# Scan tables by DMA, one wide dt step and a GpSimd product in a two-direction selective scan

### Which function is being tuned?

```python
def _selective_scan(u, dt, A, B, C, D):          # u, dt: (b, 384, 114); B, C: (b, 16, 114)
    def step(h, inp):
        u_t, dt_t, B_t, C_t = inp
        dA = jnp.exp(dt_t[..., None] * A)
        h = h * dA + dt_t[..., None] * B_t[:, None, :] * u_t[..., None]
        y = jnp.einsum('bdn,bn->bd', h, C_t)
        return (h, y)
    ...
    return y + u * D[None, :, None]

def _one_direction(xz, conv_w, conv_b, x_proj_w, dt_w, dt_b, A_log, D):
    ...
    xc = silu(causal_depthwise_conv(xin, conv_w, conv_b))
    x_dbl = einsum('bdl,cd->bcl', xc, x_proj_w)  # 12 rows for dt, 16 of B, 16 of C
    dt = softplus(einsum('brl,dr->bdl', dt_r, dt_w) + dt_b[None, :, None])
    y = _selective_scan(xc, dt, -exp(A_log), Bm, Cm, D)
    return y * silu(z)
```

### What does the change do?

Direction 1 alone is changed. The table of B for group 0 is still spread by GpSimd, at block 5. For groups 1 to 3 a zeroed tensor of 128 x 1,824 floats is written to DRAM, the values of B are written onto its diagonals by two DMAs of 57 partitions x 32 floats, and each group's table of 128 x 456 floats (228 KB) is loaded. All of these and the two loads of C (456 and 1,368 KB) are issued by the same engine in the order shown. VectorE computes dt of all three channel blocks in one instruction after unit 17 instead of one each after units 19, 21 and 23, and then dtu of channel block 0; GpSimd computes dtu of the other two in one instruction. The transposes of dtu are at blocks 9, 10, 11 instead of 10, 11, 12, with one of their banks changed; gate projections are at 12 and 15 instead of 9 and 11; fillers are 6, 16 and 4 at blocks 8, 9, 10 instead of 6 and 6 at 8 and 11.

```diff
--- before.py
+++ after.py
@@ -26,6 +26,7 @@
 STATES = 4
 GROUPS = NS // STATES
 UNIT = STATES * T
+IMG = T // 2 * B * STATES
 PERDIR = GROUPS * DK
 BLOCKS = 2 * PERDIR
 UNITS = 2 * BLOCKS
@@ -47,17 +48,16 @@
 
 
 
-PE_AT = {'var': 8, 'gate': (9, 11), 'x_proj': 5, 'dt_proj': 6, 'dt_last': 7, 'dtu': (10, 11, 12), 'skip': (15, 20)}
-ACT_AT = {'var': 9, 'gate': (11, 15), 'silu': 5, 'rows': 6, 'first': 7, 'exp': 8, 'log': 9, 'turned': (11, 13, 14), 'dx': (11, 15), 'woutc': 15}
-DVE_AT = {'s1': (15, 16), 's2': 17, 'dt': (19, 21, 23)}
-POOL_AT = (5, 6, 11, 15)
-SPREAD0 = (0, 2, 4)
+PE_AT = {'var': 8, 'gate': (12, 15), 'x_proj': 5, 'dt_proj': 6, 'dt_last': 7, 'dtu': (9, 10, 11), 'skip': (15, 20)}
+ACT_AT = {'var': 9, 'gate': (14, 17), 'silu': 5, 'rows': 6, 'first': 7, 'exp': 8, 'log': 9, 'turned': (11, 12, 13), 'dx': (14, 15), 'woutc': 15}
+DVE_AT = {'s1': (15, 16), 's2': 17}
+SPREAD0, SPREAD1 = (0, 2, 4), 5
 SOFT = ((0, 1), (1, DK))
 STEPS = len(SOFT)
 LAST_FILL = 2
 END_FILL = 1
 PRO_FILL = (2, 1, 0, 2, 2, 2)
-LOOP_FILL = {8: 6, 11: 6}
+LOOP_FILL = {8: 6, 9: 16, 10: 4}
 CONV_PE = 2
 XC_ORDER = (0, 2, 1)
 CONV_POOL = 2
@@ -66,7 +66,7 @@
 
 
 def fusion_block(nc, pat_in, wtok_in, c96_in, txt_in, win_in, c128_in, wdt_in, wout_in, wqk_in, wv_in, wp_in, wg2_in,
-                 qc_in, mask_in, back_in, out, c_rows):
+                 qc_in, mask_in, back_in, out, c_rows, d_img):
     ctx = ExitStack()
     with ctx:
         def sb(name, shape, dtype=F32):
@@ -107,6 +107,7 @@
         one = sb("one", [128, 1])
         warm = sb("warm", [128, 512], BF16)
         minus = sb("minus", [128, 128], BF16)
+        blank = sb("blank", [128, HALF * B * STATES])
         eye = sb("eye", [128, HALF])
         negA = sb("negA", [128, 2, DK, NS])
         D0 = sb("D0", [128, GROUPS * B * STATES * HALF])
@@ -196,6 +197,11 @@
 
             return k // 2 + 1 if k < TURNED else TURNED // 2 + k - TURNED + 1
 
+        def img_diagonal(h):
+
+            row = GROUPS * IMG
+            return bass.AP(d_img.tensor, 64 * h * row, [[row + 1, HALF], [HALF, GROUPS * B * STATES]])
+
         def lanes(x):
 
             return x.rearrange("p (h c) -> p h c", c=HALF)
@@ -225,7 +231,7 @@
 
         def turned_bank(i):
 
-            return bank(PREP, 128, B * 128, 256 * (i % 2))
+            return bank((PREP, TURN, PREP)[i], 128, B * 128, 256 * (i // 2))
 
         def scaled_input(d, i):
 
@@ -246,7 +252,7 @@
 
         names = ("val0 val1 head att01 att2 mask_bias rstdS masked sc1 lnA lnO conv00 conv01 ld_pat ld_wtok0 ld_wtok1 ld_96 "
                  "ld_txt ld_win ld_winz ld_128 ld_wdt ld_wout ld_tail const zero_col ones cen tap warm minus eye "
-                 "patch tok mean cenM cenA sqA varA varT lnT rstdT rstdA inp xinc conv conv2 diagc0 diagc1 cv1 xcs xp rows0 rows1 "
+                 "blank img cells d1_1 d1_2 d1_3 patch tok mean cenM cenA sqA varA varT lnT rstdT rstdA inp xinc conv conv2 diagc0 diagc1 cv1 xcs xp rows0 rows1 "
                  "c_out c_in0 c_in1 c_in2 c_in3 negA0 negA bt bT0 bT1 D0 D1 turn dT0 dT1 dT2 dTd dx skip "
                  "attz dtp xabs xexp xlog w s1 s2 dtv dtuv bu bu_half dA hs hc hc_last ysum ysum_last yturn tail yg0 yg1 ygT back0 back1 zp zs "
                  "opc cenO sqO varO rstdO xnO qke g1e glp gm1 gm2 gex wmean woutc small vp q0 sc mx "
@@ -273,15 +279,38 @@
                 sp.dma_start(dst[:], src).then_inc(s["ld_tail"], 16)
             sp.dma_start(wg2[HD:CM, :], wg2_in).then_inc(s["ld_tail"], 16)
 
-            for d in range(2):
+            def c_store(d):
                 sp.wait_ge(s["rows%d" % d], 1)
                 sp.dma_start(c_rows[d].rearrange("n (x c) -> n x c", c=HALF), rows[NS:2 * NS, d, :, 0:HALF])\
                   .then_inc(s["c_out"], 16)
+
+            def c_fetch(d, k):
+                n0, n1 = ((0, STATES), (STATES, NS))[k]
                 sp.wait_ge(s["c_out"], 16 * (d + 1))
-                for k, (n0, n1) in enumerate(((0, STATES), (STATES, NS))):
-                    sp.dma_start(cbc[:, d, n0:n1, :],
-                                 c_rows[d:d + 1, n0:n1, :].to_broadcast([128, n1 - n0, NT]))\
-                      .then_inc(s["c_in%d" % (2 * d + k)], 16)
+                sp.dma_start(cbc[:, d, n0:n1, :], c_rows[d:d + 1, n0:n1, :].to_broadcast([128, n1 - n0, NT]))\
+                  .then_inc(s["c_in%d" % (2 * d + k)], 16)
+
+            def img_fetch(q):
+                sp.wait_ge(s["cells"], 32)
+                sp.dma_start(D1[:, q * IMG:(q + 1) * IMG], d_img[:, q * IMG:(q + 1) * IMG]).then_inc(s["d1_%d" % q], 16)
+
+            c_store(0)
+            c_fetch(0, 0)
+            c_fetch(0, 1)
+            sp.wait_ge(s["blank"], 1)
+            sp.dma_start(d_img.rearrange("p (q n) -> p q n", q=GROUPS),
+                         blank[:].rearrange("p (o n) -> p o n", o=1).to_broadcast([128, GROUPS, IMG]))\
+              .then_inc(s["img"], 16)
+            c_store(1)
+            sp.wait_ge(s["img"], 16)
+            sp.wait_ge(s["bT1"], 1)
+            for h in range(2):
+                sp.dma_start(img_diagonal(h), bT[64 * h:64 * h + HALF, 1, :], allow_slow_non_contiguous=True)\
+                  .then_inc(s["cells"], 16)
+            c_fetch(1, 0)
+            c_fetch(1, 1)
+            for q in range(1, GROUPS):
+                img_fetch(q)
             sp.wait_ge(s["tail"], 1)
             sp.wait_ge(s["fin1"], CK)
             sp.dma_start(out[1, :, 0:ROW], fin[:, 1, :]).then_inc(s["outd"], 16)
@@ -308,6 +337,8 @@
             gp.memset(xnO[:], 1.0).then_inc(s["ones"], 1)
             gp.memset(g1[:], 1.0).then_inc(s["ones"], 1)
             gp.memset(fin[:, :, CK * T:ROW], 0.0).then_inc(s["tail"], 1)
+            gp.memset(blank[:], 0.0).then_inc(s["blank"], 1)
+            gp.wait_ge(s["blank"], 1)
             gp.wait_ge(s["ones"], 3)
             gp.wait_ge(s["tail"], 1)
             gp.memset(att[HD:128, :, 1, :], 0.0).then_inc(s["attz"], 1)
@@ -341,7 +372,8 @@
             gp.tensor_tensor(y, y, bt(tap[:, 1, :])[:, :, 1:T], ALU.add).then_inc(s["tap"], 1)
             def spread(d, q):
 
-                b_cols = bT[:, d, :].rearrange("p (b n o) -> p b n o", b=B, o=1)
+                b_cols = bT[:, d, :] if d == 0 else bT[:, d, 0:B * STATES]
+                b_cols = b_cols.rearrange("p (b n o) -> p b n o", b=B, o=1)
                 gp.tensor_tensor(diag_b(d)[:, q], eye[:].rearrange("p (x y c) -> p x y c", x=1, y=1)
                                  .to_broadcast([128, B, STATES, HALF]),
                                  b_cols[:, :, q * STATES:(q + 1) * STATES, :].to_broadcast([128, B, STATES, HALF]),
@@ -369,16 +401,19 @@
                 gp.wait_ge(c_load(d, q), 16)
                 gp.wait_ge(s["hs"], k + n)
                 if DVE_AT["s2"] in range(k, k + n):
-                    gp.wait_ge(s["s2"], STEPS + 1)
-                for i in range(DK):
-                    if DVE_AT["dt"][i] in range(k, k + n):
-                        gp.wait_ge(s["dtuv"], DK + i + 1)
+                    gp.wait_ge(s["dtuv"], DK + 1)
                 if k >= 2 * NHB:
                     gp.wait_ge(s["ysum"], times(k - 2 * NHB))
                 weigh(k, n)
-                if k // 2 in POOL_AT:
+                if k // 2 == SPREAD1:
                     gp.wait_ge(s["bT1"], 1)
-                    spread(1, POOL_AT.index(k // 2))
+                    spread(1, 0)
+                if DVE_AT["s2"] in range(k, k + n):
+                    gp.wait_ge(s["xcs"], 2 * DK)
+                    gp.tensor_tensor(dtu[:, 1:DK, :, 0:HALF].rearrange("p i h c -> p (i h) c"),
+                                     dt[:, 1, 1:DK, :].rearrange("p i (h c) -> p (i h) c", c=HALF),
+                                     xc[:, 1, 1:DK, :].rearrange("p i (h c) -> p (i h) c", c=HALF), ALU.mult)\
+                      .then_inc(s["dtuv"], 2)
 
             gp.wait_ge(s["ld_tail"], 112)
             gp.tensor_copy(maskb[:], mask[:]).then_inc(s["mask_bias"], 1)
@@ -494,7 +529,9 @@
                     ac.activation(rows[0:NX, 1, :, 0:HALF], lanes(bank(TURN, NX)), ACT.Copy).then_inc(s["rows1"], 1)
                 if m == ACT_AT["first"]:
                     ac.wait_ge(s["bt"], 2 * B)
-                    ac.activation(bT[:, 1, :], bank(TURN, 128, B * NS), ACT.Copy).then_inc(s["bT1"], 1)
+                    ac.activation(bT[:, 1, :].rearrange("p (q b n) -> p b q n", q=GROUPS, b=B),
+                                  bank(TURN, 128, B * NS).rearrange("p (b q n) -> p b q n", q=GROUPS, b=B), ACT.Copy)\
+                      .then_inc(s["bT1"], 1)
                     ac.wait_ge(s["dtp"], DK + 2)
                     ac.wait_ge(s["s2"], STEPS)
                     ac.activation(flat(spe[:, 0:2, :]), bank(PREP, 128, 2 * NT), ACT.Abs).then_inc(s["xabs"], 1)
@@ -728,16 +765,13 @@
                     ve.wait_ge(s["s1"], STEPS + 2)
                     ve.scalar_tensor_tensor(flat(spr[:]), flat(spw[:]), -1.0, flat(spr[:]), ALU.add, ALU.subtract)\
                       .then_inc(s["s2"], 1)
```

(19 more changed lines are left out.)

### What did one profiled run look like?

One profiled execution on the slowest core, in us unless ns is written; L12 is line 12 of the kernel. 1 busy time (PEld: TensorE's weight loads), 2 busy tenths in 40 slices (PEclk: granted clock), 3 DMA queues, 4 the chain that ended last, 5 costly groups with the idle time before them and its releaser, 6 DMA issues.

```text
span 106.4 us, 2315 instructions; the slowest of 8 cores (104.1 to 106.4 us)
## 1 busy us (share of the span) xinstructions
PE 91.1 (86%) x856; PEld 64.1 (60%) x856; DVE 78.1 (73%) x131; ACT 73.9 (69%) x182; POOL 64.9 (61%) x63
## 2 busy tenths in 40 slices
PE   5959999988989899989898688868987899998850
PEld 1356894754566666765656557645754597666650
DVE  0002189799999976899999999989999831689520
ACT  4000777799999989999997999999930106938510
POOL 7500894130899999977666999999999500400000
PEclk9999999999999999999999999999999999999999
DMA  2899850106870000788000000000000000000011
GB/s 76 167 260 267 174 122 24 31 0 122 280 307 0 0 6 6 99 229 374 9 0 0 6 0 0 0 6 0 0 0 6 0 0 0 6 0 0 0 41 35
DMA packets 3420, 7.05 MB, mean 66 GB/s; under 512 B 1248, under 2 KB 2275, under 8 KB 3152
## 3 DMA queue, kind: packets, MB, share of 16 engines
q1 hardware_dynamic: 3296, 6.81, 23.9%
q10 hardware_dynamic: 112, 0.09, 0.3%
HBM read 6.68 MB, written 0.21 MB: 65 GB/s over the span
## 4 chain that ended last, share of the span: by engine, by line
PE 50%; DVE 22%; issue 8%; POOL 8%; DMA 6%; ACT 2%; SPq 1%; DVEq 1%; POOLq 0%
PE ps L866 48%; DVE hs L705 11%; POOL hc L360 7%; DMA early<-in_wtok 6%; DVE dt L736 2%; DVE spr L729 1%; DVE prob L845 1%; POOL D L345 1%; DVE ps L636 1%; PE ps L932 1%; DVE nmax L816 1%; DVE zT L753 1%; DVE dtu L740 1%; PE ps L1146 0%; PE ps L1218 0%
## 5 line engine op out<-in xcount | busy, mean ns | idle before, releaser
L705 DVE TENSOR_TENSOR_SCAN hs<-dA,ps 128x456 f32<-128x456 f32 x48 | 49.3, 1084 | 2.2 <-PE ps L866 1.5
L360 POOL TENSOR_TENSOR hc<-hs,cbc 128x912 f32<-128x912 f32 (+1 forms) x25 | 45.2, 1832 | 4.5 <-DVE dtu L740 3.1
L413 ACT ACTIVATE dA<-dt,negA 128x226 f32<-128x226 f32 x96 | 37.3, 473 | 1.0 <-DVE dt L736 0.9
L866 PE MATMUL ps<-D,early 57*128 57x228 f32 x192 | 30.4, 394 | 3.4 <-DVE hs L705 2.5
L866 PE MATMUL ps<-c,hc 64*114 64x64 f32 (+1 forms) x360 | 21.0, 226 | 3.4 <-POOL hc L360 2.9
L866 PEld LDWEIGHTS ps<-c,hc 64*114 64x114 f32 (+1 forms) x360 | 17.1, 132 | 10.9 <-POOL hc L360 7.1
L866 PEld LDWEIGHTS ps<-D,early 57*128 57x128 f32 x192 | 14.6, 186 | 8.0 <-DVE hs L705 4.9
L345 POOL TENSOR_TENSOR D<-eye,bT 128x456 f32<-128x456 f32 x8 | 7.7, 962 | 6.6 <-DVE dtu L687 6.6
L866 PE MATMUL ps<-warm 128*128 128x512 bf16 (+1 forms) x34 | 9.0, 389 | 1.3 <-POOL warm L296 1.3
L319 POOL TENSOR_TENSOR D<-c 128x512 f32<-128x512 f32 (+1 forms) x4 | 3.6, 930 | 6.7 <-DMA c<-in_c 6.7
L443 ACT ACTIVATE sq<-cenA 96x228 f32<-96x228 f32 x2 | 0.7, 385 | 8.9 <-DVE cenA L618 8.9
(11 more groups left out here) (171 smaller groups left out, 133.1 us busy)
## 6 DMA issues: line engine op xcount, KB each, us to landing
cbc<-c_rows SPq DMA_DIRECT2D x2, 1368.0 KB, 9.5
cbc<-c_rows SPq DMA_DIRECT2D x2, 456.0 KB, 5.8
early<-in_wtok SPq DMA_DIRECT2D x2, 288.0 KB, 4.6
win<-in_win SPq DMA_DIRECT2D x2, 288.0 KB, 6.9
wqk<-in_wqk SPq DMA_DIRECT2D x1, 312.0 KB
wout<-in_wout SPq DMA_DIRECT2D x1, 288.0 KB, 7.3
c<-in_c SPq DMA_DIRECT2D x1, 262.0 KB, 6.8
early<-in_pat SPq DMA_DIRECT2D x1, 216.0 KB, 2.9
```

The source lines that it names most:

```text
L360: gp.tensor_tensor(o.rearrange("p (b n t) -> p b n t", b=n, t=T), x.rearrange("p (b n t) -> p b n t", b=n, t=T), c, ALU.mult).then_inc(s[" ...
L413: ac.activation(dst[:, n, :, lo:hi], bt(dt[:, d, i, :])[:, :, lo:hi], ACT.Exp, scale=negA[:, d, i, q * STATES + n:q * STATES + n + 1]).the ...
L705: ve.tensor_tensor_scan(o, a, b_, 0.0, op0=ALU.mult, op1=ALU.add).then_inc(s["hs"], 1)
L866: return pe.matmul(o, w, x, start=start, stop=stop, **kw)
```

### How fast was the old version?

| | |
|---|---|
| time, median of 3 runs | 107.58 us (106.96 to 108.39) |
| the profiled execution | 108.18 us, span of its slowest core 106.4 us |
| granted TensorE clock | 1.00 (2.4 GHz) on seven cores, 0.998 on one |
| VectorE busy | 78.1 us, 73%; scans 49.3 us (48 of 1,084 ns) |
| TensorE busy | 91.1 us, 86% |
| ScalarE busy | 73.9 us, 69%; decays 37.3 us |
| GpSimd busy | 64.9 us, 61%; products with C 45.2 us, spreads 7.7 us (8 of 962 ns) |
| chain that ended last | TensorE 50%, VectorE 22%, issue 8%, GpSimd 8%, DMA 6% |

### What did the forecast say?

VectorE was taken to bound 44 to 82 us if TensorE and GpSimd keep up. Engines alone, 107.6 - 1.4 - 0.5 + 1.7 = 107.4 us, plus a likeliest 3.5 us stall for late tables, gave 111 us, range 105 to 118.

### Did it help?

Slower: a run takes 8.2% more time than it did.

The changed kernel takes 116.5 us (median of 4 runs, 116.31 to 116.89) against 107.52 us before: a ratio of 1.082, 95% interval 1.073 to 1.091. The profiled execution took 116.31 us, with a span of 114.5 us on its slowest core. TensorE's mean granted clock was between 0.938 and 0.969 on all eight cores, where it was 1.00 (one core 0.998) before.

What follows compares the result with a forecast made beforehand.

Steps and rivals of the forecast that it cites:

- Where the tables would land: Direction 1 transfers: single floats done at 53 or 61 us, first table at 62 to 70; TensorE wants it at about 61.
- The wait: TensorE before the first loaded table of direction 1: a stall of 1 to 9 us, likeliest 3.5, giving 111 us.
- Three engines: Writes of B onto the diagonals: 57 partitions put them on three DMA engines, 1,216 packets each, taking 10 to 18 us.
- What stands behind the floats in the queue: Same DMA engines after the single floats: C needs another 7 us and the first table 2 to 3 us.
- The engines alone: Whole kernel without transfer delays: 107.6 - 1.4 - 0.5 + 1.7 = 107.4 us.
- -1.4 us for dt and dtu on VectorE: VectorE between scans: 2.97 us of dt and dtu work becomes one subtraction, 1.14, and one product, 0.40; 1.4 us saved.
- -0.5 us for GpSimd: GpSimd loses three spreads of 0.95 us and gains a product of about one; perhaps 0.5 us saved after 60 us.
- +1.7 us for gate projections that are no longer hidden: TensorE at blocks 12 and 15: inputs, gate and additions 2.94 us against two scans' 2.08; about 0.9 us lost each.
- The wide subtraction: VectorE's single dt subtraction of 684 columns: should cost 1.14 us, like the correction of that size.

### Why the direction was right and the size wrong

**What caused the loss.** The 3,648 single floats written to DRAM made everything behind them late. With those writes alone left out, and all other transfers kept, the kernel took 107.4 us, a ratio of 1.000 to the kernel before. The full change took 116.5, a ratio of 1.082. The floats were issued at 41.0 us and landed at 56.4; the first table, whose load waits for them, landed at 67.0; TensorE needed it at 60.2 and stood still until 67.1. With 90 filler matmuls in that wait, which keep the clock but not the time of landing, 112.9 us were measured. So 3.6 us of the 9 are the half clock behind the wait and the other 5.4 the wait. The step of the prediction that failed is the size of this stall: it allowed 3.5 us for it and nothing for the clock.

**Where the tables would land: right.** The prediction put the end of the floats at 53 to 61 us, the first table at 62 to 70, and TensorE's need at about 61. Measured were 56.4, 67.0 and 60.2.

**The wait: mis-sized.** It named a stall of 1 to 9 us, likeliest 3.5, for 111 us. The landing and the need make 6.8 us, and VectorE idled 6.93 us. The likeliest value was put below the middle of the range that the sum had given, with no row to argue for that; the middle of 62 and 70 is 66, a stall of 5 us, and 107.4 + 5 is close to the 112.9 us measured with the clock kept.

**The clock: left out.** This was the other missing term, and it is 3.6 us. A wait of 7 us in which TensorE does nothing at all is not over when it ends. The granted clock fell to 0.50 (1.2 GHz) inside the wait and came back at about 76 us, 9 us after TensorE had resumed; a gate projection took 2.90 us in that time instead of 1.55. The Trainium skill ("TensorE: Matmul & The Clock Gate", "Part 1: The HAM clock gate") says that a gate passes either half or all of the clock, by how busy the array has been; the trace agrees, with 0.50 and 1.00 as the two levels. The clue was in the kernel before, which issues filler matmuls that compute nothing it uses.

**Three engines: half of an explanation.** The prediction reasoned that 57 partitions divide by 3 at most and put all floats on three DMA engines. The Trainium skill ("DMA: Bandwidth & Descriptors", "Why a DMA increments its semaphore by 16 and not by 1") states that rule of the largest divisor up to 16. The trace agrees: the semaphore of the two writes rises three times at 49.3 us, when the first write is through, and three times at 56.3 to 56.4 us, with the second. With each write cut into 48 and 9 partitions, 2,598 packets went from 42 to 44 us instead of 763, and the kernel ran at 108.2 us, a ratio of 1.004. That did not prove the floats cheap, though. They still held up the next transfer for 12.2 us instead of 15.5. From 46 to 52 us, half of that time, the DMA share was 1.0 to 1.2 while 17 to 36 GB/s moved. So more engines alone don't make such a write fast. What the second limit is, for instance the DRAM's handling of single floats from eight cores at once, was not tried. The cut kernel came out even because its first table landed at 61.7 us, where TensorE had nothing else to do from 61.6 on.

**What stands behind the floats in the queue: right in the sum, not in its parts.** The prediction put 7 us for C and 2 to 3 us for the first table behind the end of the floats. 10.5 us were measured, but C landed 10.0 us behind the floats and the table 0.6 us after C. A part of that is not a transfer but an issue: the same engine issues them all in order, and the two loads of C took it 8.14 us to issue instead of 0.80 without the floats, so that the large one was issued only at 54.0 us. With the first table issued ahead of the large load of C the table landed at 60.3 us on one core and 62.1 on another, and the kernel took 112.5 us. TensorE's wait for the table was then 1 us or less. What was left was GpSimd's wait for the small load of C, 2.3 and 3.3 us, which is in the changed kernel too (3.0 us), hidden there by the longer one. Cores that kept their clock took 104.2 to 106.8 us, others up to 111.2.

**The engines alone: right in the sum, in part by luck.** The prediction had 107.4 us for the change without its transfers, as -1.4 us for dt and dtu on VectorE, -0.5 us for GpSimd, +1.7 us for gate projections that are no longer hidden. With the writes of single floats left out 107.4 us were measured. With all tables put back on GpSimd the ratio was 1.002 (0.997 to 1.006) in the three of ten executions in which every core kept its clock; the other seven took 109.0 to 110.7 us. The terms were less exact than the sum. The wide subtraction took 0.87 us, not 1.14, so that VectorE saved 1.7 us. The two gate projections left holes of 1.12 and 1.29 us in VectorE's scans, 2.4 us instead of 1.7. And a third hole of 0.72 us was not foreseen: TensorE waited 0.6 us for the product that had moved to GpSimd, ScalarE for TensorE, and the scan for ScalarE. The terms of VectorE add up to a loss of 1.4 us, of which the times show nothing. A hole of 0.46 us that the kernel before has is gone; what made up the rest is open.

### What carries over to other kernels?

A transfer of a few KB can be the costliest in the kernel: count its packets, see on how many engines they lie, and look at what stands behind it in its queue, when that can be issued, and when each of those is needed. Where a sum gives a landing time past the moment of need, take the middle of it and not the mild end, and price the clock as well as the wait if TensorE will have nothing to do. Before a wait is put down to the engine that a profile names, compare the time with the landings of the transfers that the same instruction waits for. Work that was free in one place, here the gate projections under VectorE's softplus, is not free in another.

### What was not expected of the hardware?

Cutting a transfer of single floats so that its packets went three to five times as fast (2,598 in 2 us, against 763 and then 511) brought its completion forward by only 3.3 us of 15.5. Afterwards the queue stood at a DMA share of 1.18 and 36 GB/s with 26 packets in 2 us, then at 1.02 and 26 GB/s with 14.
